# Second attention of a two-layer adaLN kernel: six paired groups of scores and maxima instead of seven, maxima half a batch further ahead, new orders on all engines

## The chip, the cores and the metric

The program runs on one core of one Trainium2 chip. The metric is device time in microseconds of one execution of the whole kernel; the profile is of one execution, taken by the hardware profiler. The engines are TensorE (PE; PEld is its weight load), VectorE (DVE), ScalarE (ACT), GpSimd (POOL) and SyncE (SP), which only issues DMAs here. GpSimd issues the indirect DMAs.

## What is computed

Two transformer layers over 32 sequences (batches) of 256 rows with 128 features, float32. Each layer is an adaLN-modulated causal attention of 16 heads of 8 features, followed by an adaLN-modulated mixture of 8 experts with the two best per row. Cut to the second layer's attention, on which the change works:

```python
h = _layernorm(x) * (1 + ca) + sa
qkv = h @ w_attn                       # (32, 256, 384)
att = einsum('bhqd,bhkd->bhqk', q, k) / sqrt(8)
att = where(causal, att, -inf);  att = softmax(att)   # needs each row's maximum or a bound
y = einsum('bhqk,bhkd->bhqd', att, v)
x = x + ga * (y @ w_proj)
h = _layernorm(x) * (1 + cb) + sb      # then router logits, top 2 and the experts
```

## The kernel before, in words

The kernel has four stages one after the other: attention 0, experts 0, attention 1, experts 1. Nothing is changed in the experts, and nothing that matters in attention 0.

**Software pipeline.** Both attentions use one loop, `steps`: it counts a step k from -4 to NB + 6, and each engine runs a hand-written list of stages in each step. `stage(n, work)` does `work` for batch k + n if that batch exists. Each engine works through its own list in order; semaphores tie the lists together. So the position of a stage in the list sets what is queued behind it.

**Attention 1, per batch.** GpSimd gathers the expert outputs of layer 0 (`gather_y`, four indirect DMAs), ACT weights them (`gate_y`), GpSimd adds them to the residual X (`combine_y`). VectorE takes the layernorm statistics and one Newton chain for inverse square roots (`step_roots`, `rsqrt`, three rounds of three links) and normalizes (`front_norm`). TensorE transposes (`transposed_h`), ACT scales it (`copy_h`), TensorE multiplies by the qkv weights, ACT copies q, k and v out (`copy_slots`), TensorE transposes q and k (`transposed_q`, `transposed_k`), ACT and VectorE copy them out of PSUM (`copy_qa` into QTx, `copy_k` into KTf).

**Maxima and scores.** Scores are computed in six chunks (two halves of heads, three kinds of block), each into PSUM banks 0 and 1, and ACT takes the exponential of 128x1024 values (L718). The maximum of each row of scores comes from a separate pass: six groups of matmuls into banks 2 and 3 with a causal part added (L973, L977, L982), each reduced by VectorE (`maxima`, L1382 and L1386). When all six maxima of a batch are there, q is transposed again with the maxima in a spare slot (`transposed_qm`, `copy_qm` into QTm), so that the scores come out less their maximum. `four_groups(b, c, m)` interleaves score chunk c of batch b with maximum m of batch b + 1. A score group waits for the exponential of the chunk in front of it, a maximum group for the reduction in front of it, as each has one pair of banks. Before, there are seven groups in a step: c = 0 alone, then (1, 0), (2, 1), (3, 2), (4, 3), (5, 4), then m = 5 alone.

**Behind the scores.** GpSimd masks the diagonal blocks of the exponentials (`mask`, L527), TensorE multiplies by v (`values`, L1006 and L1008), and the result goes through `copy_o`, `transposed_o`, `back_values`, `transposed_y`, `copy_y`, `projection`, `back_residual` and GpSimd's `residual`. Then come the second layernorm (`back_norm` on VectorE into hB, L1299; `back` on GpSimd, L541 and L542), the router logits, and a running top 2 and ranking for pairs of batches (`compare`, `count`, `choose`, `prefix`, `pick`, `place_rows`). GpSimd scatters the rows to the expert regions in DRAM (`scatter_h`, four indirect DMAs, L575).

GpSimd's `values` copies v into Vx; TensorE's `values(b, f, kind)` waits for `masked[f]`. GpSimd's `back(b)` waits for `xn2_ready`, which `back_norm(b)` raises.

## Time and profile before

| | us |
|---|---|
| median of 3 runs | 2183.91 |
| lowest and highest | 2170.39, 2185.13 |
| the profiled execution | 2178.59, its span 2176.5 |

| engine | busy us of the span | share |
|---|---|---|
| TensorE, matmuls | 1702.1 | 78% |
| VectorE | 1278.3 | 59% |
| GpSimd | 1088.1 | 50% |
| ScalarE | 1056.3 | 49% |

The span divides into set-up, attention 0 up to about 540 us, experts 0 up to 918, attention 1 from 920 to 1746, and experts 1. A share over the whole span mixes these stages, so the rows below are from attention 1. A row of a timeline gives the start in us, the duration, the engine, the line, and how many like instructions are merged. A bracket gives the idle time in front of it and who ended it.

### The profile page before, as it was taken

The numbers are of one execution on the slowest core, as the hardware profiler recorded it, in microseconds if no ns is written. First come the engines' busy times: TensorE is split into PE (matmuls) and PEld (weight loads), VectorE is DVE, ScalarE is ACT, GpSimd is POOL, SyncE is SP. The second block draws the span as 40 slices with busy tenths as digits, with TensorE's granted clock in tenths as the row PEclk, the third lists the DMA queues.
The fourth block names the chain that finished last, engine by engine and source line by source line (L and its number), as shares of the span: only waits on it lengthen the run. The fifth ranks groups of instructions, "written<-read, shape, count | busy, mean of one in ns | idle before, by whom it ended". The sixth has DMA issues, their size and how long they took to land. (4 is left out here: it accounts for less than half of the span.)

```text
span 2176.5 us, 47757 instructions
## 1 busy us (share of the span) xinstructions
PE 1702.1 (78%) x16481; PEld 1220.0 (56%) x16481; DVE 1278.3 (59%) x3638; ACT 1056.3 (49%) x1771; POOL 1088.1 (50%) x1392
## 2 busy tenths in 40 slices
PE   5888888872678999748888888888888549999990
PEld 2444444441368888625555555555555338888880
DVE  6888888877911221135677777777776513333337
ACT  3999999991712222114444444444443113333336
POOL 2555555551054444234657777777765523344430
PEclk7999999995589999959999999999999569999995
DMA  1011110101056666510001111111110166666657
GB/s 51 21 36 36 36 34 29 36 26 31 0 163 183 187 185 181 134 29 15 23 26 36 35 36 36 38 37 34 38 30 26 39 165 199 198 199 197 203 177 232
DMA packets 135125, 185.88 MB, mean 85 GB/s; under 512 B 17899, under 2 KB 108015, under 8 KB 134944
## 3 DMA queue, kind: packets, MB, share of 16 engines
q1 hardware_dynamic: 116576, 148.32, 22.1%
q0 software_dynamic: 17280, 34.64, 6.7%
q8 instruction: 110, 1.80, 0.4%
q10 hardware_dynamic: 1088, 0.53, 0.2%
q14 instruction: 71, 0.58, 0.1%
HBM read 146.49 MB, written 37.85 MB: 85 GB/s over the span
## 5 line engine op out<-in xcount | busy, mean ns | idle before, releaser
L527 POOL TENSOR_SCALAR_AFFINE_SELECT probs_all<-probs_all 128x512 f32<-128x512 f32 (+1 forms) x384 | 316.7, 832 | 378.2 <-ACT probs_all L715 220.6
L1179 PE MATMUL ps<-xT,probs_all 128*128 128x256 f32 x1136 | 283.9, 393 | 40.5 <-DMA probs_all<-exp 27.1
L718 ACT ACTIVATE probs_all<-ps 128x1024 f32<-128x1024 f32 x192 | 196.5, 1023 | 225.7 <-PE ps L962 123.4
L643 POOL DMA_INDIRECT y_dram<-yo,ids x142 | 139.4, 982 | 228.9 <-issue 196.9
L1179 PEld LDWEIGHTS ps<-xT,probs_all 128*128 128x128 f32 x1136 | 207.6, 193 | 82.2 <-issue 33.5
L1653 DVE COPY xT<-ps 128x256 f32<-128x256 f32 x142 | 60.3, 424 | 316.2 <-PE ps L1167 316.2
L1203 PE MATMUL ps<-probs_all,tanh 128*128 128x128 f32 x1704 | 213.5, 275 | 1.8 <-DVE yo L1674 1.2
L1203 PEld LDWEIGHTS ps<-probs_all,tanh 128*128 128x128 f32 x1704 | 207.0, 192 | 6.0 <-issue 1.5
L1382 DVE TENSOR_REDUCE QKx<-ps 128x4 f32<-128x1024 f32 x128 | 156.8, 1225 | 79.0 <-PE ps L982 77.9
L715 ACT ACTIVATE probs_all<-tanh 128x1024 f32<-128x1024 f32 x192 | 199.1, 1077 | 0.0
L962 PE MATMUL ps<-QT,KT_all 32*128 32x256 f32 x1024 | 152.3, 413 | 59.2 <-ACT probs_all L718 31.6
L706 ACT ACTIVATE tanh<-ps 128x1024 f32<-128x1024 f32 x192 | 188.5, 1055 | 6.6 <-PE ps L913 6.6
L816 ACT ACTIVATE tanh<-ps 128x1024 f32<-128x1024 f32 x71 | 72.7, 1023 | 243.5 <-PE ps L1203 225.4
L623 POOL DMA_INDIRECT xg<-h_dram,idx x142 | 136.0, 958 | 79.6 <-POOL idx L619 55.0
L1006 PE MATMUL ps<-probs_all,Vx 128*32 128x256 f32 x2048 | 159.1, 395 | 4.8 <-POOL probs_all L527 3.0
L973 PE MATMUL ps<-KT_all,QTa 32*128 32x256 f32 x1024 | 151.1, 414 | 10.9 <-DVE QKx L1382 5.8
L552 POOL DMA_INDIRECT yin<-y_dram,slots x128 | 123.7, 967 | 66.3 <-issue 34.4
L824 ACT ACTIVATE tanh<-ps,probs_all 128x256 f32<-128x256 f32 x142 | 59.5, 470 | 184.5 <-PE ps L1179 184.5
L962 PEld LDWEIGHTS ps<-QT,KT_all 32*128 32x128 f32 x1024 | 99.0, 192 | 88.5 <-ACT probs_all L718 47.5
L1386 DVE TENSOR_REDUCE QKx<-ps 128x8 f32<-128x1024 f32 x64 | 78.4, 1226 | 109.0 <-PE ps L982 109.0
L1189 PE MATMUL ps<-oT,probs_all 128*128 128x256 f32 x568 | 134.4, 379 | 0.1
L1189 PEld LDWEIGHTS ps<-oT,probs_all 128*128 128x128 f32 x568 | 102.5, 190 | 11.3 <-issue 0.3
(278 smaller groups left out, 3543.1 us busy)
## 6 DMA issues: line engine op xcount, KB each, us to landing
probs_all<-exp SPq DMA_DIRECT2D x71, 707.0 KB, 4.3
probs_all<-exp SPq DMA_DIRECT2D x71, 512.0 KB, 4.2
modB<-mod_dram SPq DMA_DIRECT2D x64, 192.0 KB, 3.2
xg<-x_dram SPq DMA_DIRECT2D x71, 130.0 KB, 3.6
y_dram<-yo SPq DMA_DIRECT2D x71, 128.0 KB
probs_all<-y_dram SPq DMA_DIRECT2D x32, 256.0 KB, 4.0
X<-x SPq DMA_DIRECT2D x32, 128.0 KB, 3.0
h_dram<-hB SPq DMA_DIRECT2D x32, 128.0 KB, 3.2
```

The lines of the kernel that those rows point to most:

```text
L527: nc.gpsimd.affine_select(out=v, in_=v, compare_op=ALU.is_ge, fill=0.0, base=0, pattern=[[0, v.shape[1]], [1, P]], channel_multiplier=-1). ...
L643: nc.gpsimd.indirect_dma_start(out=y_dram[1][:, :], out_offset=bass.IndirectOffsetOnAxis(ids[j % 8][:, s_:s_ + 1], 0), in_=yo[j % 4][:, s_ ...
L706: nc.scalar.activation(tanh[f][:, :], ps[:, 2 * f:2 * f + 2, :].rearrange("p a b -> p (a b)"), ACT.Tanh, scale=QK_SCALE / SOFTCAP).then_in ...
L715: nc.scalar.activation(dst, tanh[f][:, :], ACT.Exp, scale=SOFTCAP).then_inc(q["exp_done"][f], 1)
L718: nc.scalar.activation(dst, ps[:, 0:2, :].rearrange("p a b -> p (a b)"), ACT.Exp, scale=QK_SCALE).then_inc(q["exp_done"][f], 1)
L962: last = nc.tensor.matmul(ps[:, i, v * S:(v + 1) * S], KTf[b.parity][rows, 2 * kind + v, 0:P], QTm[b.parity][rows, kind * S:(kind + 1) * S ...
L973: nc.tensor.matmul(ps[:, 2 + i, v * S:(v + 1) * S], QTx[rows, kind_x * S + P:(kind_x + 1) * S], KTf[x.parity][rows, 2 * kind_x + v, :], st ...
L1006: last = nc.tensor.matmul(o, v[:, 0, :], probs[f][:, first:first + S], start=f == 0 and kind == 0, stop=False)
L1179: last = nc.tensor.matmul(o[:, f * ST:(f + 1) * ST], we[j.slot(4)][:, f * P:(f + 1) * P], xT[j.phase % 2][:, :], start=True, stop=True)
L1189: last = nc.tensor.matmul(ps[:, 6, g * ST:(g + 1) * ST], we[j.slot(4)][:, at:at + P], hz[j.phase % 2][:, f * ST:(f + 1) * ST], start=f == ...
L1203: last = nc.tensor.matmul(ps[:, bank, s_ * P:(s_ + 1) * P], hid[j.phase % 2][:, h0 + f * ST + s_ * P:h0 + f * ST + (s_ + 1) * P], we[j.slo ...
L1382: ins = V.reduce_max(QKs[:, b.parity, 1, 0, 8 * kind + 4 * half:8 * kind + 4 * half + 4, HD], ps[:, 2:4, :].rearrange("p r (v n) -> p (r v ...
```

## The change

- Six groups in a step: score chunk c of batch b goes with maximum (c + 3) mod 6, so chunks 0 to 2 go with maxima 3 to 5 of batch b + 1 and chunks 3 to 5 with maxima 0 to 2 of batch b + 2. `MAXIMA` is put in the order of the chunks, so both are always of one kind and of opposite halves.
- QTx has two buffers and K four (`KTr`), by batch number.
- Everything in front is one step earlier: gather_y and combine_y for batch k + 5, front_norm 4, transposed_h 3, transposed_q and copy_k 2. The loop begins at -5. scatter_h is for batch k - 6 instead of k - 7.
- `transposed_q` and `transposed_k` share a semaphore (tq_psum), `transposed_qm` has its own (tqm_psum).
- The Newton rounds are cut in two parts (one and two rounds), with a maximum between.
- The lists of TensorE, ACT, VectorE and GpSimd in attention 1 are set anew.

```diff
-        MAXIMA = ((1, 0), (1, 1), (0, 0), (0, 1), (0, 2), (1, 2))
+        MAXIMA = ((0, 0), (0, 1), (0, 2), (1, 0), (1, 1), (1, 2))
...
-            for k in range(-4, NB + 7):
+            for k in range(-5, NB + 7):
...
 # GpSimd's list
+                        stage(5, gather_y)
                         stage(0, mask, 0, 0)
-                        stage(4, gather_y)
+                        stage(1, values)
                         stage(0, mask, 0, 1)
+                        stage(5, combine_y)
                         stage(0, mask, 0, 2)
-                        stage(1, values)
-                        stage(4, combine_y)
+                        stage(-2, back)
                         stage(0, mask, 1, 0)
-                        stage(-2, back)
                         stage(0, mask, 1, 1)
                         stage(-1, residual)
                         stage(0, mask, 1, 2)
-                        stage(-7, scatter_h)
+                        stage(-6, scatter_h)
...
 # ScalarE
-                    wait(act, q["max_psum"], b.index(6, 0))
-                    nc.scalar.activation(QTx, ps[:, 4, :], ACT.Copy).then_inc(q["qa_ready"], 1)
+                    wait(act, q["max_psum"], b.index(6, -6))
+                    nc.scalar.activation(QTx[b.parity], ps[:, 4, :], ACT.Copy).then_inc(q["qa_ready"], 1)
...
                         stage(0, exponential, 0, 0)
-                        stage(1, copy_qa)
+                        stage(2, copy_qa)
+                        stage(0, exponential, 0, 1)
                         stage(-1, copy_o)
-                        stage(0, exponential, 0, 1)
-                        stage(2, copy_h)
                         stage(0, exponential, 0, 2)
-                        stage(2, copy_slots)
+                        stage(5, gate_y)
+                        stage(0, exponential, 1, 0)
                         stage(-1, copy_y)
-                        stage(4, gate_y)
-                        stage(0, exponential, 1, 0)
+                        stage(1, copy_qm)
                         stage(0, exponential, 1, 1)
+                        stage(3, copy_h)
+                        stage(0, exponential, 1, 2)
                         stage(-3, copy_h2)
-                        stage(0, exponential, 1, 2)
-                        stage(1, copy_qm)
+                        stage(3, copy_slots)
...
 # TensorE
-                def four_groups(b, c, m):
+                def four_groups(b, c):
...
-                    x = b.plus(1)
-                    scored, maximal = c is not None and b.exists(), m is not None and x.exists()
+                    m = (c + 3) % 6
+                    x = b.plus(1 + c // 3)
+                    scored, maximal = b.exists(), x.exists()
...
-                        four_groups(b, 0, None)
-                        stage(1, transposed_q)
+                        four_groups(b, 0)
+                        stage(-1, values, 1, 1)
+                        stage(2, transposed_q)
+                        four_groups(b, 1)
                         stage(-1, values, 1, 2)
-                        four_groups(b, 1, 0)
-                        stage(2, transposed_h)
+                        stage(2, transposed_k)
+                        four_groups(b, 2)
                         stage(-1, transposed_o)
                         stage(0, values, 0, 0)
-                        four_groups(b, 2, 1)
-                        stage(2, qkv_products, 0)
-                        stage(2, qkv_products, 1)
+                        four_groups(b, 3)
+                        stage(0, values, 0, 1)
                         stage(-1, transposed_y)
-                        four_groups(b, 3, 2)
-                        stage(0, values, 0, 1)
+                        stage(1, transposed_qm)
+                        four_groups(b, 4)
                         stage(-1, projection)
-                        four_groups(b, 4, 3)
                         stage(0, values, 0, 2)
+                        stage(3, transposed_h)
+                        four_groups(b, 5)
                         stage(-3, transposed_h2)
-                        four_groups(b, 5, 4)
+                        stage(3, qkv_products, 0)
+                        stage(3, qkv_products, 1)
                         stage(0, values, 1, 0)
-                        four_groups(b, None, 5)
-                        stage(2, transposed_k)
-                        stage(0, values, 1, 1)
                         stage(-4, prefix)
                         stage(-3, router_logits)
-                        stage(1, transposed_qm)
...
 # VectorE
+                        stage(1, maxima, 3, 4)
+                        stage(-4, compare)
+                        stage(1, maxima, 4, 5)
+                        stage(2, copy_k)
                         step_roots(b, 0)
+                        stage(1, maxima, 5, 6)
+                        stage(-1, back_values)
                         step_roots(b, 1)
-                        stage(3, front_norm)
-                        stage(1, maxima, 0, 1)
-                        stage(-1, back_values)
-                        stage(-2, back_norm)
-                        stage(1, maxima, 1, 2)
-                        stage(-4, compare)
-                        stage(1, maxima, 2, 3)
+                        stage(2, maxima, 0, 1)
+                        step_roots(b, 2)
                         stage(-4, count)
                         stage(-5, place_rows)
+                        stage(2, maxima, 1, 2)
                         stage(-1, back_residual)
-                        stage(1, maxima, 3, 4)
+                        stage(4, front_norm)
+                        stage(-2, back_norm)
+                        stage(1, clear_maxima)
+                        stage(2, maxima, 2, 3)
                         stage(-4, choose)
-                        stage(1, maxima, 4, 6)
-                        stage(2, copy_k)
                         stage(-3, back_logits)
                         stage(-4, pick)
-                        stage(1, clear_maxima)
```

## Rows read from the trace of the kernel before

**Rows 1.** Timeline of ACT: first exponentials of batch 0 and of batch 31.

```profile
982.18 1.02 ACT L718 ACTIVATE probs_all<-ps 128x1024 f32<-128x1024 f32 x1 [0.88 <-PE ps L962]
...
1687.95 1.02 ACT L718 ACTIVATE probs_all<-ps 128x1024 f32<-128x1024 f32 x1 [2.17 <-PE ps L962]
```

**Rows 2.** Busy by stretch: us, busy of each engine (count), PEclk, DMA, GB/s.

```profile
1000.00:1300.00 300.00, 253.32 (x3146) 162.61 (x3146) 214.32 (x538) 139.23 (x232) 196.10 (x247) 0.99 0.11 29
```

**Rows 3.** Timeline of PE over one batch: heads of groups, and the qkv products.

```profile
1301.01 1.13 PE L962 MATMUL ps<-QT,KT_all 32*128 32x256 f32 x8 [0.78 <-ACT QT L692]
...
1308.42 1.46 PE L888 MATMUL ps<-wqkv_sb,hT 128*128 128x384 f32 x4
...
1313.24 0.48 PE L962 MATMUL ps<-QT,KT_all 32*128 32x256 f32 x2 [0.49 <-ACT probs_all L718]
...
1316.12 0.38 PE L966 MATMUL ps<-QT,KT_all 32*128 32x128 f32 x2 [0.47 <-DVE QKx L1382]
...
1319.15 1.16 PE L977 MATMUL ps<-KT_all,QTa 32*128 32x128 f32 x16 [0.75 <-DVE QKx L1386]
```

**Rows 4.** Timeline of DVE over the same batch and the next.

```profile
1303.49 0.58 DVE L1287 TENSOR_TENSOR roots<-roots 128x4 f32<-128x4 f32 x1
...
1307.66 0.59 DVE L1299 TENSOR_SCALAR permB<-X,mvB,roots 128x128 f32<-128x128 f32 x2
...
1314.75 1.23 DVE L1382 TENSOR_REDUCE QKx<-ps 128x4 f32<-128x1024 f32 x1 [0.48 <-PE ps L982]
...
1320.88 1.23 DVE L1386 TENSOR_REDUCE QKx<-ps 128x8 f32<-128x1024 f32 x1 [1.79 <-PE ps L982]
1322.03 1.21 DVE L1372 TENSOR_TENSOR KT_all<-ps,own_rows 128x1024 f32<-128x1024 f32 x1
...
1335.34 0.48 DVE L1441 TENSOR_TENSOR tanh<-tanh,earlier 128x256 f32<-128x256 f32 x1
...
1336.46 0.41 DVE L1409 TENSOR_TENSOR attn<-ps,modB 128x256 f32<-128x256 f32 x1
```

**Rows 5.** Timeline of POOL over one batch.

```profile
1303.43 0.63 POOL L527 TENSOR_SCALAR_AFFINE_SELECT probs_all<-probs_all 128x512 f32<-128x512 f32 x1 [1.61 <-ACT probs_all L718]
1304.24 0.97 POOL L552 DMA_INDIRECT yin<-y_dram,slots  x1 [0.18 <-issue]
...
1309.07 1.69 POOL L527 TENSOR_SCALAR_AFFINE_SELECT probs_all<-probs_all 128x512 f32<-128x512 f32 x2
...
1315.51 0.68 POOL L541 TENSOR_TENSOR permB<-permB,modB 128x256 f32<-128x256 f32 x1
...
1318.57 1.09 POOL L527 TENSOR_SCALAR_AFFINE_SELECT probs_all<-probs_all 128x1024 f32<-128x1024 f32 x1 [0.33 <-ACT probs_all L718]
...
1323.72 0.97 POOL L575 DMA_INDIRECT x_dram<-permA,places  x1 [0.31 <-issue]
```

**Rows 6.** Timeline of POOL at the stage's start: the first combine.

```profile
928.54 0.72 POOL L562 TENSOR_TENSOR ycomb<-yin 128x256 f32<-128x256 f32 x1 [3.03 <-ACT yin L700]
```

**Rows 7.** Timeline of DVE and POOL together at the stage's end.

```profile
1724.09 0.90 DVE L1434 TENSOR_TENSOR tanh<-LG 128x256 f32<-128x256 f32 x1
1724.80 0.74 POOL L542 TENSOR_TENSOR permA<-permA,modB 128x256 f32<-128x256 f32 x1
1725.03 0.79 DVE L1441 TENSOR_TENSOR tanh<-tanh,earlier 128x256 f32<-128x256 f32 x1
```

**Rows 8.** Timeline of PE at the stage's start: first maximum, a later group.

```profile
950.70 2.08 PE L973 MATMUL ps<-KT_all,QTa 32*128 32x256 f32 x8 [5.06 <-ACT QTa L686]
...
983.92 0.80 PE L962 MATMUL ps<-QT,KT_all 32*128 32x256 f32 x2 [0.73 <-ACT probs_all L718]
...
985.94 0.61 PE L982 MATMUL ps<-causal,identb 128*128 128x256 bf16 x2
```

**Rows 9.** Busy by stretch at the stage's start, columns as in rows 2.

```profile
970.00:980.00 10.00, 7.59 (x44) 4.96 (x42) 4.11 (x6) 0.59 (x1) 0.00 (x0) 0.50 0.02 7
...
990.00:1000.00 10.00, 8.01 (x112) 4.29 (x108) 4.32 (x4) 6.01 (x10) 4.88 (x8) 1.00 0.04 9
```

More of the change, by code:

```diff
@@ L165, in adaln_kernel @@
         QTm = [QT[i][:, 0:4 * S].bitcast(f32) for i in range(2)]
-        QTx = QTa[:, 0:4 * S].bitcast(f32)
+        QTx = [QTa[:, i * 4 * S:(i + 1) * 4 * S].bitcast(f32) for i in range(2)]
+        KTr = [KT_all[:, i * 8 * S:(i + 1) * 8 * S].bitcast(f32).rearrange("p (v n) -> p v n", v=4) for i in range(4)]
         Vx = [sb(f"Vx{i}", [P, 2, H, 32]) for i in range(2)]
@@ L250, in adaln_kernel @@
             own = (("qk_psum", "hidden_ready", "slots_ready", "front_dve", "onehot_ready", "perm_ready", "perm_scaled", "perm_used"),
[L251 removed]
+                   ("tq_psum", "tqm_psum", "qa_ready", "k_ready", "max_psum", "max_done", "cleared",
                     "up_act", "z_ready", "mid_psum", "s_ready", "ids_ready", "ranking", "ranked", "tops_ready"))[l]
@@ L374, in step @@
                 def step(b, stage):
-                    stage(4, front_loads)
+                    stage(4 + l, front_loads)
                     stage(0, back_loads)
@@ L666, in copy_slots @@
                 def copy_slots(b):
-                    wait(act, q["tq_psum"], b.index(2, -2))
+                    wait(act, q["tqm_psum"], b.index(1, -1))
                     act.wait_ge(q["qkv_psum"], b.index(2, 2))
@@ L877, in transposed_h @@
                         wait(pe, q["qa_ready"], b.index(1, 0))
+                        wait(pe, q["qk_ready"], b.index(1, -1))
                     for t in range(2):
@@ L961, in four_groups @@
                                 rows = slice(64 * half + 32 * i, 64 * half + 32 * i + 32)
-                                last = nc.tensor.matmul(ps[:, i, v * S:(v + 1) * S], KTf[b.parity][rows, 2 * kind + v, 0:P],
+                                last = nc.tensor.matmul(ps[:, i, v * S:(v + 1) * S], KTr[b.index() % 4][rows, 2 * kind + v, 0:P],
                                                         QTm[b.parity][rows, kind * S:(kind + 1) * S], start=True, stop=True)
@@ L965, in four_groups @@
                                 rows = slice(64 * half + 32 * i, 64 * half + 32 * i + 32)
-                                last = nc.tensor.matmul(ps[:, i, v * P:(v + 1) * P], KTf[b.parity][rows, v, P:S],
+                                last = nc.tensor.matmul(ps[:, i, v * P:(v + 1) * P], KTr[b.index() % 4][rows, v, P:S],
                                                         QTm[b.parity][rows, (v // 2) * S + P:(v // 2 + 1) * S], start=True, stop=True)
@@ L972, in four_groups @@
                                 rows = slice(64 * half_x + 32 * i, 64 * half_x + 32 * i + 32)
[L973 to L974 removed]
+                                nc.tensor.matmul(ps[:, 2 + i, v * S:(v + 1) * S], QTx[x.parity][rows, kind_x * S + P:(kind_x + 1) * S],
+                                                 KTr[x.index() % 4][rows, 2 * kind_x + v, :], start=v == 0, stop=False)
                             if maximal and kind_x == 2:
                                 rows = slice(64 * half_x + 32 * i, 64 * half_x + 32 * i + 32)
[L977 to L978 removed]
+                                nc.tensor.matmul(ps[:, 2 + i, v * P:(v + 1) * P], QTx[x.parity][rows, (v // 2) * S:(v // 2) * S + P],
+                                                 KTr[x.index() % 4][rows, v, 0:P], start=v == 0, stop=False)
                     if maximal:
@@ L989, in transposed_qm @@
                     if b.plus(1).exists():
-                        pe.wait_ge(q["qkv_ready"], b.index(2, 4))
-                    slots_transposed(b, 0, 4, q["tq_psum"])
+                        pe.wait_ge(q["qa_ready"], b.index(1, 2))
+                    else:
+                        wait(pe, q["qk_ready"], b.index(1, 0))
+                    slots_transposed(b, 0, 4, q["tqm_psum"])
                 def values(b, f, kind):
@@ L1285, in rsqrt, with newton @@
                 c.link(V.tensor_scalar(r.bitcast(i32), i0.bitcast(i32), -1.0, float(MAGIC), ALU.mult, ALU.add))
-                for _ in range(3):
+                chain_n["n"] = n
+                newton(c, 1)
+            def newton(c, times):
+                r, v, i0, a = [roots[:, i, 0:chain_n["n"]] for i in range(4)]
+                for _ in range(times):
                     c.link(V.tensor_tensor(a, r, r, ALU.mult))
@@ L1303, in step_roots @@
                 def step_roots(b, part):
-                    if b.index() < -3 or b.index() >= NB + 2:
+                    if b.index() < -3 - l or b.index() >= NB + 2:
+                        return
+                    if part == 2:
+                        newton(chain["r"], 2)
+                        chain["r"].end()
                         return
@@ L1310, in step_roots @@
                         rsqrt(chain["r"], *sources)
-                        chain["r"].end()
                         return
-                    c = chain["r"] = Chain(dve, q["roots_dve"], ROOTS[l], lambda steps_, n_: b.index(steps_, 3 * steps_ + n_))
+                    c = chain["r"] = Chain(dve, q["roots_dve"], ROOTS[l], lambda steps_, n_: b.index(steps_, (3 + l) * steps_ + n_))
                     norms = []
-                    if b.plus(3).exists():
-                        f = b.plus(3)
+                    f = b.plus(3 + l)
+                    if f.exists():
                         if l == 0:
@@ L1389, in clear_maxima @@
                 def clear_maxima(b):
-                    dve.wait_ge(q["tq_psum"], b.index(2, 2))
+                    dve.wait_ge(q["tqm_psum"], b.index(1, 1))
                     V.memset(QKs[:, b.parity, :, 0, :, HD], 0.0).then_inc(q["cleared"], 1)
```

20 lines of the change are left out of this document (7 added, 13 removed).

## Prediction

> **What bounds the kernel now.** I read the page's busy shares first, then the busy time of each engine by stretch, the waits of the second attention, and the timeline of one of its batches on each engine. Only the second attention (920 to 1746 us) is touched in substance; the 32 first exponentials of its batches begin between 982.18 and 1687.95 us [rows 1], so its period is (1687.95 - 982.18) / 31 = 22.77 us. In a stretch of it TensorE is busy 84% at a granted clock of 0.99, VectorE 71%, GpSimd 65% [rows 2]. No engine is full, so the period is set by hand-overs. TensorE's timeline shows seven groups of scores and maxima in a period, with a stall in front of most: the first group (scores alone) waits 0.78 us for ACT's copy of q, the seventh (a maximum alone) 0.75 us for VectorE's reduction [rows 3]. The reader is to see one ring there: group, reduction of banks 2 and 3 by VectorE, next group. From 1313.24 to 1316.12 us it turns once, in 2.88 us: 1.51 us until the reduction starts at 1314.75, 1.23 us of reduction, 0.14 us to the next group [rows 3, 4]. A group with four 128-wide blocks starts its reduction after 1.73 us (1319.15 to 1320.88), so such a turn takes 3.1 us [rows 3, 4].
>
> **The change, part by part.**
>
> *Seven groups become six.* The lone first score chunk (1.13 us of TensorE at 1301.01 [rows 3], and its stall) goes beside a maximum. Matmul work per batch hardly falls: paired groups take 1.3 to 1.65 us of TensorE each, and I make it 18.8 us before (22.7 minus 3.9 of stalls) and 18.0 after.
>
> *The ring afterwards.* Let Gn be the start of the group of score chunk n. Five of six distances are turns of the ring: 4 x 2.88 + 3.1 = 14.6 us. The sixth, from G5 to the next batch's G0, holds more TensorE work than a turn: group 1.65, transposes of h2 0.4, the qkv products 1.29 (L888, 1308.42 to 1309.71), values 0.57, prefix and router logits 0.75: 4.7 us. Sum 19.3 us.
>
> *VectorE between reductions.* The next operation starts 1.14 us behind a reduction (1320.88, 1322.03) [rows 4], so 2.88 - 1.14 = 1.74 us of other work is free in a turn. The new order puts copy_k (1.13) and the statistics part of the roots (1.4) between maxima 4 and 5, where 2.0 us are free: +0.54. Between 5 and 0 stand back_values 0.79 and the first root steps 1.27: +0.32. Between 0 and 1 stand six Newton links of 0.20 us each and, by turns, count (1335.34 to 1336.46, 1.12 us) or place_rows (about 1.1) [rows 4]: +0.56. Compare adds 0.1 on the mean. The period by this ring is 19.3 + 1.5 = 20.8 us, and 20.3 while ranking has not begun. That would be 2.0 us a batch won.
>
> *GpSimd.* Here is the step that I think decides. back(b-2) now stands on GpSimd in front of mask(1,0), and back_norm(b-2), for which it waits, has moved on VectorE from behind the first reduction of the step to behind the one called maxima(2, 1, 2). Behind back on the same queue stand three masks, residual, four scatters, the four gathers of the next step and mask(0,0); for that mask waits values(0,0) on TensorE, and behind that stand G3, G4 and the very reduction from which back_norm follows. This is a loop through one whole period:
> - from that reduction's start to back_norm's end: 1.14 + residual product 0.34 + front_norm 0.64 + back_norm 0.59 (L1299) [rows 4] = 2.71, and about 0.17 to GpSimd's start;
> - back, a mask, residual, mask(1,2): before, 1315.51 to 1319.66 is 4.15 with 0.33 of waiting [rows 5]; with a second 0.61 mask that is 4.43;
> - scatters, from 1319.66 to 1324.69 (the last starts at 1323.72 and takes 0.97): 5.03 [rows 5]; gathers, 1304.06 to 1309.07: 5.01, plus 0.1 of issue gap behind another DMA; mask(0,0) 0.63 [rows 5];
> - values 0.15 + 0.57, then 1.51 to the reduction of maximum 0, then 1.14 + 1.2 + 1.1 = 3.45 to that of maximum 1.
>
> Sum: 2.88 + 4.43 + 5.03 + 5.1 + 0.63 + 0.72 + 1.51 + 3.45 = 23.75 us. This is 1 us over today's period and 3 over the ring, so nothing else in the step can hide it. Before, back_norm was early in the step (1307.66) and back came behind mask(1,0) at 1315.51 [rows 4, 5]: the loop had 7 us of slack. If W, the time between the reductions of maxima 0 and 1, were only a turn of the ring, the sum is 23.2.
>
> *What collides in W.* combine_y starts 3.03 us behind the last gather when GpSimd waits for it (landing, then ACT's gating) [rows 6], runs three additions and products of about 0.8 us each, and mask(0,2) (1.06) follows: GpSimd is busy from 3.03 to about 6.7 us behind the last gather. The six Newton links start 0.63 + 0.72 + 1.51 + 1.14 = 4.0 us behind that gather, in the middle. The trace of before shows what then happens: a Newton link of 0.16 us took 0.58 from 1303.49, while a mask ran from 1303.43 to 1304.06 [rows 4, 5], once in each batch; and at the end of the stage L1434 took 0.90 us and L1441, 0.48 us at 1335.34, took 0.79 beside GpSimd's L542: two held up in a row [rows 4, 7]. The first link then ends at 4.6, the second slips in front of the third combine operation, the third waits until 5.5, the fourth slips in, and one more waits for the mask until 6.8; count or place_rows takes it to 7.4 to 8.1, against 6.3 without collision. The loop becomes 24.9 to 25.6 us; I take 25.3.
> The Trainium skill, SBUF — State Buffer, section SBUF: two separate sides, says the read and write port pair that VectorE and GpSimd share is an exclusive lock held for the whole instruction, taken by VectorE operations with two SBUF inputs against a GpSimd one that reads SBUF; the trace agrees with its 0.58 against 0.16 us. By that rule the loop is 25.3, without it 23.75.
>
> *How many periods.* Scatters begin with step 6 and gathers end with batch 31, so the loop has both in 20 periods (b = 6 to 25). Without the scatters it is 18.7, without the gathers too, and the ring's 20.3 or 20.8 rules: 5 periods at 20.3 in front, 5 at 20.8 behind, and the first, partly at half clock, about 22 (24.1 before).
>
> *Front of the pipeline.* It is half a pass deeper. Before, the six maxima of batch 0 ran alone from 950.70 us on, mostly at a granted clock of 0.50 [rows 8, 9]. Now three of them run in one step (from about 958, since copy_h of batch 0 waits behind gate_y of batch 2 on ACT, until 950 by my count of three gather rounds from 920.8), and the next step has six again (3 of batch 0, 3 of batch 1) with qkv products at either end: at about 4 us for a cold turn (a group from 983.92 ends with its causal part at 986.55, 2.63 us later, against 1.47 warm) [rows 8] the first exponential comes at about 999, not 982: +17 us (bounds +8 if the clock rises early, +22). The tail loses 1 us.
>
> Other edits cost nothing: the second QTx and the four KT slots are the same copies elsewhere; splitting rsqrt issues the same links; the waits on tqm_psum and qk_ready end microseconds before they are asked for. In the first attention one empty step is added.
>
> **Sum**, against the profiled execution's 2178.6 us: 17 - 2 - 1 + 5 x (20.3 - 22.77) + 20 x (25.3 - 22.77) + 5 x (20.8 - 22.77) = 14 - 12.3 + 50.6 - 9.9 = +42 us: 2221. The median of the runs is 5.3 us above the profiled one: 2226.
>
> **Rivals.**
> 1. *The GpSimd loop without collisions* (23.75): 20 x 0.98 instead of 20 x 2.53, 31 us less: 2195. For it: the order of 0.1 us decides which operation goes first. Against it: GpSimd is busy nearly without gap where the links fall.
> 2. *The ring rules everywhere* (20.8), the other side: 20 x (-1.97) = -39 in place of +51: 2136. It needs GpSimd's stretch from back to mask(0,0) to be 3 us shorter than its 15.2, or back_norm to come earlier than I read it. It decides from a loop below 23.2: there the 20 periods win back the front. Against it: the indirect DMAs took 0.97 us wherever I looked [rows 5], and GpSimd waits for nothing in that stretch.
> 3. *TensorE's clock falls.* In the loop TensorE waits 3.8 us in one piece for mask(0,0), and in the rows of before it waits at most 0.78 us at a time [rows 3]. The stage shows both levels: 0.50 (1.2 GHz) from 970 to 980, where lone maxima keep TensorE busy 7.6 of 10 us, and 1.00 (2.4 GHz) from 990 on, behind the denser groups with scores [rows 9]. Cold, the stretch from values(0,0) to the reduction is 1.7 us longer, of which the collision takes back a part: loop about 26.3, and 2246; cold throughout, TensorE's own work is about 29 us a batch and the time 2310.
> The Trainium skill, TensorE: Matmul & The Clock Gate, section HAM oscillation, warns that idle gaps between bursts of matmuls bring the slower clock back; the row at 970 agrees, and whether 3.8 us suffice no row of before shows.
>
> **Chances.** Collision case 0.44; rival 1 0.20; rival 2 0.16; rival 3 0.17; others 0.03. The range that leaves out rival 2 and the far end of rival 3 is 2185 to 2262. One per cent, 22 us, is about what a measurement can tell here: faster 0.16, within 1% 0.21 (mostly rival 1), slower 0.63. The likeliest case alone spans 2210 to 2238.
>
> **What the new profile would show.** If I am right: GpSimd's L541 idle for VectorE's L1299; TensorE's L1006 idle for GpSimd's L527, some 3 to 4 us a batch; a period near 25 in the middle and near 20.5 at both ends; Newton links of 0.5 us and more, two or three a batch; six groups. TensorE's L973 waiting for L1382 with nothing on L1006 would mean the ring rules and I am wrong. A granted clock under 0.95 between 1100 and 1600 us would be rival 3.

## The result, and the profile of the changed kernel

| | before, us | after, us |
|---|---|---|
| median (4 runs each) | 2181.88 | 2231.56 |
| lowest and highest | 2170.39, 2185.13 | 2228.79, 2234.16 |
| the profiled execution | 2178.59 | 2232.3 |
| its span | 2176.5 | 2230.5 |

The changed kernel is slower by 2.4%: the ratio is 1.0237, its 95% interval 1.0197 to 1.0278. The forecast was 2226. The page of the changed kernel, its head, the row of the granted clock over 40 slices (each digit in tenths of full speed), and one group (line, engine, operation, count; busy us and mean ns; idle time in front and who ended it):

```profile
span 2230.5 us, 47812 instructions
PE 1713.4 (77%) x16480; PEld 1210.0 (54%) x16481; DVE 1324.5 (59%) x3651; ACT 1068.9 (48%) x1771; POOL 1084.4 (49%) x1392
...
PEclk7999999995599999759999998899999669999995
...
L1009 PE MATMUL ps<-probs_all,Vx 128*32 128x256 f32 x2048 | 171.1, 421 | 92.2 <-POOL probs_all L528 90.2
```

The shares are almost those of before, so they explain nothing. The last row does: the products with v (`values`, now L1009) wait 90 us for GpSimd's mask. Where the time lies is read from one operation that runs once a batch. These are the starts of `copy_o` for batches 0, 6, 26 and 31 in the changed kernel's ACT timeline, behind the first exponential of batch 0:

```profile
999.09 1.02 ACT L719 ACTIVATE probs_all<-ps 128x1024 f32<-128x1024 f32 x1
...
1021.49 0.60 ACT L727 ACTIVATE oT<-ps 128x512 f32<-128x512 f32 x1
...
1157.21 0.60 ACT L727 ACTIVATE oT<-ps 128x512 f32<-128x512 f32 x1
...
1666.97 0.60 ACT L727 ACTIVATE oT<-ps 128x512 f32<-128x512 f32 x1
...
1763.90 0.60 ACT L727 ACTIVATE oT<-ps 128x512 f32<-128x512 f32 x1 [3.48 <-issue]
```

The same four in the kernel before:

```profile
1007.72 0.60 ACT L726 ACTIVATE oT<-ps 128x512 f32<-128x512 f32 x1
...
1144.38 0.60 ACT L726 ACTIVATE oT<-ps 128x512 f32<-128x512 f32 x1
...
1599.12 0.60 ACT L726 ACTIVATE oT<-ps 128x512 f32<-128x512 f32 x1
...
1710.51 0.60 ACT L726 ACTIVATE oT<-ps 128x512 f32<-128x512 f32 x1 [3.13 <-PE ps L1008]
```

Differences of these starts give the whole account:

| stretch | before | after | change |
|---|---|---|---|
| up to copy_o of batch 0 | 1007.72 | 1021.49 | +13.8 |
| 6 periods, batches 0 to 6 | 22.78 each | 22.62 each | -1.0 |
| 20 periods, batches 6 to 26 | 22.74 each | 25.49 each | +55.0 |
| 5 periods, batches 26 to 31 | 22.28 each | 19.39 each | -14.4 |
| sum | | | +53.4 |

The spans differ by 54.0 us, so nothing else moved. The loss is the 20 periods that hold both scatters and gathers, as forecast, and a deeper front. One of these periods, on three engines. GpSimd (start, duration, idle in front and who ended it):

```profile
1330.07 1.10 POOL L528 TENSOR_SCALAR_AFFINE_SELECT probs_all<-probs_all 128x1024 f32<-128x1024 f32 x1
1331.32 1.04 POOL L576 DMA_INDIRECT x_dram<-permA,places  x1 [0.15 <-issue]
...
1336.50 0.98 POOL L553 DMA_INDIRECT yin<-y_dram,slots  x1 [0.30 <-issue]
...
1340.30 0.94 POOL L553 DMA_INDIRECT yin<-y_dram,slots  x1 [0.30 <-issue]
1341.26 0.64 POOL L528 TENSOR_SCALAR_AFFINE_SELECT probs_all<-probs_all 128x512 f32<-128x512 f32 x1
...
1344.17 0.72 POOL L563 TENSOR_TENSOR ycomb<-yin 128x256 f32<-128x256 f32 x1 [1.35 <-ACT yin L701]
...
1346.69 1.09 POOL L528 TENSOR_SCALAR_AFFINE_SELECT probs_all<-probs_all 128x1024 f32<-128x1024 f32 x1 [0.20 <-POOL X L566]
1352.31 0.69 POOL L542 TENSOR_TENSOR permB<-permB,modB 128x256 f32<-128x256 f32 x1 [4.52 <-DVE permB L1306]
...
1355.57 1.09 POOL L528 TENSOR_SCALAR_AFFINE_SELECT probs_all<-probs_all 128x1024 f32<-128x1024 f32 x1
```

TensorE, where that mask ends its wait:

```profile
1341.95 1.08 PE L1009 MATMUL ps<-probs_all,Vx 128*32 128x256 f32 x8 [3.79 <-POOL probs_all L528]
1342.96 0.80 PE L963 MATMUL ps<-QT,KT_all 32*128 32x256 f32 x2
```

VectorE, from the reduction of maximum 0 to `back_norm` (L1306):

```profile
1345.70 1.23 DVE L1392 TENSOR_REDUCE QKx<-ps 128x4 f32<-128x1024 f32 x1 [2.46 <-PE ps L983]
1346.84 0.96 DVE L1294 TENSOR_TENSOR roots<-roots 128x4 f32<-128x4 f32 x1
...
1349.52 1.23 DVE L1392 TENSOR_REDUCE QKx<-ps 128x4 f32<-128x1024 f32 x1
...
1351.62 0.60 DVE L1306 TENSOR_SCALAR permB<-X,mvB,roots 128x128 f32<-128x128 f32 x2
```

The loop closes: eight indirect DMAs from 1331.32 to 1341.24, then mask(0,0), then L1009 after a stall of 3.79 us, the group of maximum 0, two reductions, back_norm, and `back` (L542) after 4.52 us of idle, with the next scatters behind it. And this is the changed kernel's busy time by stretch (us, busy of PE, PEld, DVE, ACT, POOL with counts, granted clock, DMA share, GB/s), against 0.99 in [rows 2]:

```profile
1200.00:1560.00 360.00, 282.25 (x3401) 169.99 (x3403) 266.54 (x618) 158.65 (x256) 240.07 (x300) 0.91 0.12 33
```

So the clock fell as well, from 1.00 in the same 360 us of the kernel before. Both causes that the forecast kept apart are present.

### The profile page after: what moved, and what is told of

Same layout as the page of the kernel before. It is cut to its first block and busy times, and to the rows that moved or that the text cites. A ratio compares the mean times of both kernels' runs of the same rounds, so it can differ in the third digit from the quotient of the medians.

```text
span 2230.5 us, 47812 instructions
## 1 busy us (share of the span) xinstructions
PE 1713.4 (77%) x16480; PEld 1210.0 (54%) x16481; DVE 1324.5 (59%) x3651; ACT 1068.9 (48%) x1771; POOL 1084.4 (49%) x1392
## 5 line engine op out<-in xcount | busy, mean ns | idle before, releaser
L1009 PE MATMUL ps<-probs_all,Vx 128*32 128x256 f32 x2048 | 171.1, 421 | 92.2 <-POOL probs_all L528 90.2
L963 PE MATMUL ps<-QT,KT_all 32*128 32x256 f32 x1024 | 166.1, 446 | 34.4 <-DVE QKx L1392 23.4
L974 PE MATMUL ps<-KT_all,QTa 32*128 32x256 f32 x1024 | 169.0, 454 | 5.4 <-DVE QKx L1392 2.4
L1009 PEld LDWEIGHTS ps<-probs_all,Vx 128*32 128x32 f32 x2048 | 45.0, 112 | 167.0 <-POOL probs_all L528 133.0
L890 PE MATMUL ps<-wqkv_sb,hT 128*128 128x384 f32 x256 | 104.4, 533 | 16.0 <-ACT hT L664 16.0
```

The costliest lines, as they stand in the source:

```text
L963: last = nc.tensor.matmul(ps[:, i, v * S:(v + 1) * S], KTr[b.index() % 4][rows, 2 * kind + v, 0:P], QTm[b.parity][rows, kind * S:(kind + 1 ...
L974: nc.tensor.matmul(ps[:, 2 + i, v * S:(v + 1) * S], QTx[x.parity][rows, kind_x * S + P:(kind_x + 1) * S], KTr[x.index() % 4][rows, 2 * kin ...
L1009: last = nc.tensor.matmul(o, v[:, 0, :], probs[f][:, first:first + S], start=f == 0 and kind == 0, stop=False)
```

## The experiments

All are timed against the kernel before on the same chip. "Period" is the mean over batches 6 to 26, "first six" over batches 0 to 6, both from copy_o as above. "Max 0 to max 1" is the mean distance of those two reductions over batches 8 to 25. It holds whatever stretches that turn: held-up links of VectorE, a slow clock, or a wait of TensorE. For before, after and each run:

| | median us | ratio (95%) | first six | period | max 0 to max 1 |
|---|---|---|---|---|---|
| before | 2181.88 | | 22.78 | 22.74 | 2.96 |
| after | 2231.56 | 1.0237 (1.0197 to 1.0278) | 22.62 | 25.49 | 4.13 |
| e1 back behind the scatters | 2226.84 | 1.0216 (1.017 to 1.0262) | 23.10 | 25.44 | 4.76 |
| e2 back_norm earlier | 2204.44 | 1.0129 (1.0097 to 1.0161) | 22.60 | 24.36 | 5.10 |
| e3 more TensorE work | 2213.3 | 1.0174 (1.014 to 1.0207) | 22.62 | 24.98 | 4.69 |
| e4 no combine | 2192.37 | 1.0085 (1.0057 to 1.0112) | 20.50 | 24.82 | 3.47 |
| e5 gathers behind mask(0,0) | 2194.08 | 1.0081 (1.0051 to 1.0111) | 21.27 | 24.37 | 5.43 |
| e6 GpSimd's old order | 2185.63 | 1.0041 (1.0022 to 1.0059) | 20.51 | 24.01 | 4.42 |
| e7 the same, and VectorE | 2154.96 | 0.9898 (0.9868 to 0.9929) | 20.73 | 22.84 | 4.13 |
| e8 e3 and e4 | 2162.7 | 0.9937 (0.9912 to 0.9963) | 20.49 | 23.36 | 3.24 |
| e9 roots spread out | 2172.0 | 0.9977 (0.9961 to 0.9992) | 23.18 | 22.45 | 3.73 |
| e10 one edit to before | 2202.53 | 1.0117 (1.0094 to 1.014) | 22.60 | 24.04 | 4.39 |

### Which hand-over carries the loop: e1, e2

```diff
 # e1, GpSimd
-                        stage(-2, back)
                         stage(0, mask, 1, 0)
...
                         stage(-6, scatter_h)
+                        stage(-2, back)
 # e2, VectorE
                         step_roots(b, 2)
+                        stage(-2, back_norm)
                         stage(-4, count)
...
                         stage(4, front_norm)
-                        stage(-2, back_norm)
```

> Only GpSimd's back(b-2) is moved, from in front of mask(1,0) to behind scatter_h of the same step. Theory A (the loop back_norm, back, masks, scatters, gathers, mask(0,0), values(0,0), maxima 0 and 1 sets the period): back no longer waits, but scatters and gathers still stand between mask(1,2) and mask(0,0), and mask(1,2) waits for the last exponential, 3.8 us behind the reduction of maximum 1. Loop: 3.8 + 1.09 + 5.0 + 1.4 + 5.1 + 0.63 + 0.7 + 1.5 + 3.6 = 22.8 us in place of 25.5, so 20 x 2.7 = 54 us less: about 2178. GpSimd's wait of 4 to 5 us for back_norm is gone. Rival B (VectorE's own order, with its collisions, sets the period): the period stays at 25 and the time within 1% of the changed kernel's 2231.

> Only VectorE's back_norm(b-2) is moved, from behind the reduction of maximum 1 to right behind the last Newton links. Theory A: back starts some 3.5 us earlier against the reduction of maximum 0, until mask(1,2) waits for the last exponential: loop 22.0 to 22.5 us, 20 x 3.2 = 64 us less, about 2168. Rival B: VectorE has the same work in front of the reduction of maximum 2 and 0.6 us more in front of that of maximum 1, so the period stays at 25.5 or grows by 0.6: 2231 to 2243.

e1 missed: the period stayed at 25.44. GpSimd in one period of e1:

```profile
1382.65 1.09 POOL L528 TENSOR_SCALAR_AFFINE_SELECT probs_all<-probs_all 128x1024 f32<-128x1024 f32 x1 [1.43 <-ACT probs_all L719]
...
1388.83 0.69 POOL L542 TENSOR_TENSOR permB<-permB,modB 128x256 f32<-128x256 f32 x1
...
1395.25 0.64 POOL L528 TENSOR_SCALAR_AFFINE_SELECT probs_all<-probs_all 128x512 f32<-128x512 f32 x1
```

`back` (L542) no longer waits for VectorE, but mask(1,2) now waits for the last exponential (1.43 us), and behind it stand the same eight DMAs and mask(0,0): 12.6 us from the one mask to the other, with `back` now among them, against 11.2 in the changed kernel (1330.07 to 1341.26). TensorE's L1009 still waits 3.34 us there. So there is a second loop on the same stretch, through TensorE's groups and the exponentials, and in e1 it is hardly shorter: beside the first loop I had left it out, and in costing e1 I had used a full clock and no added collisions, where max 0 to max 1 rose to 4.76. e2 gives 1.1 of the 3 us that I expected. The reduction of maximum 0 at 1332.86 now comes 0.2 us behind the start of the combine (1332.64), where it came 1.5 us behind in the changed kernel (1345.70, 1344.17). So all three operations of the combine fall on the links, and max 0 to max 1 becomes 5.10, near the 5.0 that the forecast had for the changed kernel. Neither edit refutes the hand-over to `back`. I read them so, that it is one of two chains of like length over the eight DMAs; in the changed kernel the second has no `back` in it and would be some 1.4 us shorter, an estimate from the two distances between the masks. No run shows the two apart.

### The clock and the collisions: e3, e4, e8

```diff
 # e3, TensorE's transposed_o
-                    for t in range(2):
+                    for r_ in range(7 * 2 if l == 1 and 6 <= b.index() <= 25 else 2):
+                        t = r_ % 2
 # e4, GpSimd's combine_y; e8 has both
-                    c.link(nc.gpsimd.tensor_tensor(ycomb[:, :, :], both[:, 0], both[:, 1], ALU.add))
...
+                    c.link(of=3)
```

> In steps 7 to 26 TensorE repeats the four transposes of transposed_o seven times instead of once (the same data to the same place), 3.2 us of work in the place where it waits 3.8 us for mask(0,0). Theory C (of the loop's 25.5 us some 1.7 are TensorE's slow clock behind that wait): granted clock near 1.0 again, 1.5 us instead of 2.7 from the group to the reduction of maximum 0, period 23.8, 20 x 1.7 = 34 us less: about 2198. Rival D (the clock falls outside of the loop and costs nothing): period 25.5 and 2231. If the extra work is in the way itself, slower than 2231.

> Leaves out combine_y's three GpSimd operations in attention 1 (its semaphore is raised all the same), so X lacks the output of experts 0. GpSimd waits for back_norm afterwards anyway, so its own time is not the bound. Theory E (these operations hold up VectorE's Newton links by 0.65 us a period on the mean, and up to 1.5 in the five first periods): 20 x 0.6 + 5 x 1.5 = 20 us less: about 2212, and no link longer than 0.2 us but for masks. Rival F (no collision of weight): 2231. If GpSimd's total work were the bound, 20 x 2.4 = 48 us less: 2183.

> Both edits at once: TensorE repeats transposed_o's transposes in steps 7 to 26 and GpSimd's combine operations are left out (X lacks the output of experts 0). Warm alone gave 24.98 us a period, no combine alone 24.82, the changed kernel 25.49. Theory H (the clock and the collisions cover for each other: each alone gives little, since a group that ends earlier puts the Newton links into the combine operations): both together give the bare loop, 23.2 to 23.8 us, more than the two gains of 0.5 and 0.7 added. Additive rival: 24.3. Total 2192 less 20 x 1.2 = about 2170.

In the place of the stall, e3 repeats transposes whose result is the same. Busy by stretch of e3, then of e8, columns as before:

```profile
1200.00:1560.00 360.00, 306.68 (x3836) 206.43 (x3835) 268.84 (x633) 159.56 (x257) 245.46 (x304) 0.98 0.12 34
```

```profile
1200.00:1560.00 360.00, 319.21 (x4083) 215.25 (x4081) 267.44 (x675) 169.27 (x274) 229.00 (x280) 1.00 0.12 36
```

The clock is back at 0.98, and yet the period falls by only 0.5 us, since max 0 to max 1 grows from 4.13 to 4.69: from the start of values to the reduction of maximum 0 it is now 2.2 us, not 3.4 (means over batches 10 to 27), and the links fall on the combine again. Without the combine but cold (e4) the period falls by 0.7. Both together (e8) give 2.1, to 23.36. Were the two causes additive, e8 would be at 25.49 - 0.51 - 0.67 = 24.3. So slow clock and collisions cover for each other, each hiding part of what the other costs, and with both gone the bare sum of the forecast, 23.75, is within 0.4 us.

How much the collisions are is read from the grouped rows of VectorE, 1200 to 1560 us. The changed kernel:

```profile
L1294 DVE TENSOR_TENSOR roots<-roots 128x4 f32<-128x4 f32 x42 | 17.8, 424 | 1.0
L1295 DVE SCALAR_TENSOR_TENSOR roots<-roots 128x4 f32<-128x4 f32 x42 | 15.4, 368 | 1.4
```

e8, where the same two operations are L1292 and L1293, and the first operation of the roots is L1283:

```profile
L1283 DVE TENSOR_SCALAR roots<-mvF 128x2 f32<-128x2 f32 x16 | 12.7, 793 | 0.0
...
L1292 DVE TENSOR_TENSOR roots<-roots 128x4 f32<-128x4 f32 x45 | 8.6, 190 | 1.0
...
L1293 DVE SCALAR_TENSOR_TENSOR roots<-roots 128x4 f32<-128x4 f32 x45 | 7.3, 163 | 1.5
```

0.42 and 0.37 us against 0.19 and 0.16. So e8 has no collisions to speak of between maxima 0 and 1, but it is not free of them: L1283, in front of maximum 0, takes 0.79 us on the mean where 0.16 is its time alone. e4 also answers what ailed the first six batches: without the combine they take 20.50 us each, not 22.62. The forecast has 20.6 for the six (one of 22 and five of 20.3), though the first of e4, 19.3, is its shortest. e4 came to 2192.37, where I had expected 2212. In the profiles it gains 13.3 us in the 20 periods (12 expected) and 12.7 in the first six (7.5 expected for five), and 10.6 more by copy_o of batch 0 (1010.92 against 1021.49), a gain in front that I had not counted.

### GpSimd's order: e5, e6, e10

```diff
 # e5 moves gather_y behind mask(0,0) and nothing else. e6, shown here, has the whole list of before
-                        stage(5, gather_y)
                         stage(0, mask, 0, 0)
-                        stage(1, values)
+                        stage(5, gather_y)
                         stage(0, mask, 0, 1)
-                        stage(5, combine_y)
                         stage(0, mask, 0, 2)
-                        stage(-2, back)
+                        stage(1, values)
+                        stage(5, combine_y)
                         stage(0, mask, 1, 0)
+                        stage(-2, back)
 # e10: in the kernel before, the reverse edit
+                        stage(4, gather_y)
                         stage(0, mask, 0, 0)
-                        stage(4, gather_y)
```

> Only GpSimd's gather_y is moved, behind mask(0,0) instead of in front of it. The run with back at the end kept a period of 25.4: mask(1,2), waiting for the last exponential, scatters, gathers and mask(0,0) made a second loop. Theory A2 (what costs are the gathers between mask(1,2) and mask(0,0)): mask(0,0) comes 5.1 us earlier and TensorE's wait of 3.8 us in front of values(0,0) goes; the next limit is mask(0,1), now behind the gathers, for which values(0,1) waits in front of G4. Period 22 to 22.8, 20 x 3 = 60 us less than the changed kernel: about 2172. Rival B2 (GpSimd's queue is as long either way, the wait only moves to mask(0,1)): period 25 and 2220 to 2231.

> GpSimd's whole list in the order of the kernel before (mask(0,0), gathers, mask(0,1), mask(0,2), values, combine, mask(1,0), back, mask(1,1), residual, mask(1,2), scatters), all else as changed. Theory A2: both loops are cut; what is left is the ring with VectorE's surplus (20.8), plus back's wait for back_norm, plus collisions: period 21.4 to 22.3, 20 x 3.6 = 72 us less than the changed kernel, about 2160, a little under the kernel before. Rival G (six groups and VectorE's new order are themselves no gain): 2177 or more.

> The kernel before with one edit: GpSimd's gather_y in front of mask(0,0) instead of behind it. The loop in the old order: mask(1,2) 1.09, scatters 5.0, gathers 5.1, mask(0,0) 0.6, values(0,0) 0.7, then 11.3 us from the group of score chunk 2 to the end of the last exponential and 0.2 to GpSimd: 24.0 us in place of 22.8. About 20 periods x 1.2 = 25 us slower than the kernel before: 2200 against 2175, a few us more if the granted clock falls. Rival (the old order has slack for it, as the seven groups are slower): no change, 2175.

e10 puts the suspected order alone into a kernel that has seven groups, the old depth and the old VectorE list. It costs 1.3 us a period, 20 periods long and not in the first six (22.60), and 25.0 us in all (2202.53 against 2177.57 on that chip). Forecast were 24.0 and 2200. Its waits, 1200 to 1560 us (total, times, longest), show the wait of values for the mask, which the kernel before has nowhere in that stretch:

```profile
PE ps L1006 <- POOL probs_all L527: 27.8, 15, 3.0
```

Against it stands the same row of the changed kernel:

```profile
PE ps L1009 <- POOL probs_all L528: 59.2, 29, 4.1
```

The 4.39 us from max 0 to max 1 in e10 are this wait, as values(0,0) stands between those two groups there, and not held-up links. So four scatters and four gathers between mask(1,2) and mask(0,0) are enough to make the loop. e5 takes the gathers out of it in the changed kernel: 1.1 us a period, less than the 3 expected, since max 0 to max 1 grows to 5.43, the most of all runs. That is not the links either, which took 0.15 or 0.16 us each in the turn shown below. TensorE waits there for mask(0,1), now behind the gathers, and then for an exponential (means over batches 10 to 27: 1.0 and 0.9 us), and VectorE waits for TensorE. One such turn, PE and then DVE, and e5's busy by stretch:

```profile
1370.22 0.64 PE L1009 MATMUL ps<-probs_all,Vx 128*32 128x256 f32 x8 [1.63 <-POOL probs_all L528]
...
1375.63 1.23 DVE L1392 TENSOR_REDUCE QKx<-ps 128x4 f32<-128x1024 f32 x1 [2.65 <-PE ps L983]
```

```profile
1200.00:1560.00 360.00, 298.67 (x3600) 186.14 (x3592) 262.86 (x652) 163.08 (x270) 252.38 (x311) 0.90 0.12 34
```

The clock is as low as in the changed kernel, though TensorE's longest wait in that stretch is only 1.9 us, and in e10 it is 1.00 with waits of up to 3.0. So the clock does not hang on the one long stall alone. What this slow clock costs e5 was not measured.

e6 takes 1.5 us and gives the first six their 20.5, so with GpSimd's new order undone the loss is 0.41% in place of 2.37%. It missed 2160, as max 0 to max 1 is still 4.42: what is left was then looked for on VectorE.

### Can the six groups win: e7, e9

```diff
 # e7 and e9, GpSimd: as e6. e7, VectorE
                         stage(-4, compare)
+                        stage(-5, place_rows)
                         stage(1, maxima, 4, 5)
...
                         step_roots(b, 2)
-                        stage(-4, count)
-                        stage(-5, place_rows)
+                        stage(-2, back_norm)
                         stage(2, maxima, 1, 2)
                         stage(-1, back_residual)
                         stage(4, front_norm)
-                        stage(-2, back_norm)
+                        stage(-4, count)
 # e9, VectorE: every part of the roots one slot earlier, both norms behind maximum 0
-                        step_roots(b, 0)
+                        step_roots(b, 1)
                         stage(1, maxima, 5, 6)
                         stage(-1, back_values)
-                        step_roots(b, 1)
+                        step_roots(b, 2)
                         stage(2, maxima, 0, 1)
+                        stage(-2, back_norm)
+                        stage(4, front_norm)
...
                         stage(2, maxima, 2, 3)
+                        step_roots(b.plus(1), 0)
```

> GpSimd's list as in the kernel before; on VectorE back_norm behind the last Newton links, place_rows behind compare, count behind front_norm. Theory A2 with the ring: no turn has more than 0.54 us too much, GpSimd's own work is 19.9 us, period 20.8 to 21.5; 20 x 4.3 = 86 us less than the changed kernel, about 2140 to 2150, faster than both. If collisions rule instead (links beside combine whatever the order), 22.3 and 2165.

> GpSimd's list as in the kernel before, and VectorE's roots spread out of the way: the statistics part for the next step behind the reduction of maximum 2 (the turn with most room), the first part behind copy_k, the second behind back_values; back_norm and front_norm between maxima 0 and 1, count between 1 and 2, place_rows behind compare. Theory: of the 22.8 us of the run with both lists changed, about 1.5 are Newton links held up by combine_y and surplus between maxima 4 and 5; with the links gone from there the reductions of maxima 0 and 1 are 3 us apart, not 4, and the period is 21.3 to 21.8. 20 x 1.2 = 24 us under that run: 2130 to 2140. Rival (GpSimd's list, 19.9 us of work and its waits, is the bound at 22.8): 2155.

e7 is faster than both kernels: 2154.96 us, ratio 0.9898. Its period, 22.84, is the old one. The win is in the first six periods (12.3 us) and the last five (12.9), less 11.4 for the front and 2.1 in the middle: 11.8 us. The two profiles differ by 17.0, and the rest lies behind copy_o of batch 31. The runs spread there from 460 to 467 us, so I do not put that part down to the edit. The ring's 20.8 is still not reached: max 0 to max 1 is 4.13, and the collisions have found another operation. VectorE of e7, grouped, 1200 to 1560 us:

```profile
L1285 DVE TENSOR_SCALAR roots<-mvF 128x2 f32<-128x2 f32 x15 | 18.8, 1252 | 0.0
```

The first operation of the roots, on two elements a partition, takes 1.25 us on the mean, beside the pair of masks behind the gathers. One such case on VectorE:

```profile
1420.94 1.52 DVE L1285 TENSOR_SCALAR roots<-mvF 128x2 f32<-128x2 f32 x1
```

and what GpSimd does at that time:

```profile
1420.75 1.68 POOL L528 TENSOR_SCALAR_AFFINE_SELECT probs_all<-probs_all 128x512 f32<-128x512 f32 x2
```

e9 tried to get the links away from the combine, and missed its 2130 to 2140. The links did move, but what stands beside the combine now is the norms, 1.08 and 1.02 us in place of 0.59:

```profile
1352.21 1.08 DVE L1306 TENSOR_SCALAR permB<-X,mvB,roots 128x128 f32<-128x128 f32 x2
1353.32 1.02 DVE L1306 TENSOR_SCALAR hF<-X,mvF,roots 128x128 f32<-128x128 f32 x2
```

The period gains 0.4 us over e7, and the first six lose 2.4 each. Most of that loss stands between the reductions of maxima 4 and 5, which are 5.64 us apart in batches 3 to 7, against 3.77 in e7. The first Newton links are now there, beside the pair of masks behind the gathers, VectorE and then GpSimd:

```profile
1095.18 1.62 DVE L1295 SCALAR_TENSOR_TENSOR roots<-roots 128x4 f32<-128x4 f32 x1
```

```profile
1095.09 1.69 POOL L528 TENSOR_SCALAR_AFFINE_SELECT probs_all<-probs_all 128x512 f32<-128x512 f32 x2
```

## Why the prediction held, and where it did not

The forecast was 2226 and the runs gave 2231.56. Its sum, against the profiled execution, was +42 us, and +53.7 came. About half of that gap does not show in the medians, by luck: the forecast added 5.3 us, as the median of before lay that far above its profiled execution, and the median of the changed kernel lies 0.7 below its own. By its own steps:

- **The GpSimd loop** held in place, count and size: 25.49 us in 20 periods, against 25.3. `back` waits for L1306, L1009 for the mask, and e10 shows the DMA stretch as a cause by itself. That the loop must close through `back` is not shown: e1, without that hand-over, has 25.44 by a chain that the forecast did not have. The term is 4 us short.
- **What makes up the 25.3** did not hold. In the period shown, from back_norm's reduction on: 2.79 to `back`, 4.35 to the end of mask(1,2), 10.09 to mask(0,0), 0.69 to L1009, 1.01 to the group, 2.74 to the reduction, 3.82 to the next: 25.49. The step "What collides in W" wanted 25.3 - 20.3 = 5.0 for the last and got 3.82 here, 4.13 on the mean. "Values 0.15 + 0.57, then 1.51" wanted 2.23 and got 1.01 + 2.74 = 3.75, as the clock fell: with it back at 0.98 (e3) this is 2.2 on the mean. Two errors, of -1.2 and +1.5, cancel here. With the clock back at 0.98 the last turn is longer: e3 has 4.69.
- **Rival 3, the clock,** was written as another case with its own 26.3. It is no alternative: stall and slow clock came with the loop, and took back more of the collisions than I allowed. Why the clock fell is not settled, as e5 has 0.90 without such a stall. The sign that I had named, a granted clock under 0.95, is there. With the Trainium skill, TensorE: Matmul & The Clock Gate, section HAM oscillation, which says that idle gaps between bursts bring the slow clock back, this trace agrees: 0.91 with a stall of 3.79 us, against 1.00 in the same stretch of before, where no wait is over 1.1.
- **Rival 1, the loop without collisions,** is near what e8 is, where the links between maxima 0 and 1 run free: 23.36 against 23.75.
- **Rival 2, the ring everywhere,** failed at the stretch that it needed to be 3 us shorter; where the ring does rule, behind the loop, it was near the forecast: of the last five periods three took 20.2 us on the mean, against 20.8. The other two, 17.3 and 18.9, come when no maxima are left (the last reduction is at 1730.20), which the sum had not counted. So the five were 19.39, and 4.6 us more were won than in the sum.
- **The step that failed** is "20.3 while ranking has not begun": the first six took 22.62, and 13.4 us of the expected win did not come (with the one period of 22 among the six). I had let collisions act only inside the loop. The links between maxima 5 and 0 of one early step, VectorE in the changed kernel:

```profile
1048.67 0.72 DVE L1285 TENSOR_SCALAR roots<-mvB 128x2 f32<-128x2 f32 x1
1049.42 0.17 DVE L1286 TENSOR_SCALAR roots<-roots 128x4 int32<-128x4 int32 x1
1049.62 0.58 DVE L1287 TENSOR_SCALAR roots<-roots 128x4 int32<-128x4 int32 x1
1050.24 0.16 DVE L1294 TENSOR_TENSOR roots<-roots 128x4 f32<-128x4 f32 x1
1050.44 1.04 DVE L1295 SCALAR_TENSOR_TENSOR roots<-roots 128x4 f32<-128x4 f32 x1
```

  GpSimd beside them:

```profile
1047.84 0.72 POOL L563 TENSOR_TENSOR ycomb<-yin 128x256 f32<-128x256 f32 x1 [2.75 <-ACT yin L701]
1048.64 0.72 POOL L564 TENSOR_TENSOR ycomb<-ycomb,modG 128x256 f32<-128x256 f32 x1
1049.44 0.74 POOL L566 TENSOR_TENSOR X<-X,ycomb 128x256 f32<-128x256 f32 x1
1050.38 1.09 POOL L528 TENSOR_SCALAR_AFFINE_SELECT probs_all<-probs_all 128x1024 f32<-128x1024 f32 x1 [0.20 <-POOL X L566]
```

  Max 5 to max 0 is 4.63 us on the mean of batches 1 to 6, 3.49 in e4 without the combine. That is 1.1 of the 2.1 us a period between 22.62 and 20.50. Most of the rest is in the next two turns (over batches 2 to 7, max 0 to max 1 3.33 against 3.02 and max 1 to max 2 3.56 against 3.12). Without scatters GpSimd is early, so the combine meets the earlier part of the roots. The lock that the forecast cited from the Trainium skill, SBUF — State Buffer, section SBUF: two separate sides, fits both places: in the late period L1294 (from 1346.84) ends within 0.02 us of the mask from 1346.69, and here the three long operations (L1285, L1287, L1295) end within 0.03 us of L564, L566 and the mask. But L1285 and L1287 have one tensor input, which is not the case that the forecast quoted. That section names a two-port mode of VectorE beside it, and no row shows the mode in which they ran.
- **The front**: the first exponential began at 999.09, forecast about 999. The first period behind it, to the first exponential of batch 1 at 1017.67, took 18.6 us, where the sum has about 22 (24.1 before). So by copy_o of batch 0 only 13.8 us of the 17 are left.

The misses together, by the stretches of copy_o: 13.4 (first six) + 4.4 (the 20 periods, at 2.75 for 2.53) - 4.6 (last five) - 3.2 (front) + 1.3 (all that is behind, where 1 less was forecast) = 11.3, which is 53.7 - 42.4, the sum before it was rounded. Right in the place of the loss and near in total, the forecast was saved in part by errors of opposite sign.

## What to carry to other kernels

Before moving a stage in a software pipeline, draw each loop that leads through one engine's queue and back through the others, with every DMA issue in it: e10 shows that one swap of a mask with four gathers costs 1.2%, though no engine was full in that kernel. Price collisions wherever small operations of VectorE can meet GpSimd's, for every stage of the pipeline and not only the one that is expected to bind. And treat two costs in one loop as able to cover for each other: remove them singly and together, as either run alone here (0.5 and 0.7 us) would have named neither.

## What was not expected of the hardware

- An operation of VectorE on 2 or 4 elements a partition, 0.16 us alone, often took 0.5 to 1.1 us beside GpSimd's masks and additions, and up to 1.77 beside a pair of masks (e6, L1285 at 1175.63). The moves tried here only changed which one pays (e7: L1285 at 1.25 us on the mean; e9: the norms and, early, the first links).
- The mean granted clock from 1200 to 1560 us lay between its two levels, at 0.91, with one stall of up to 4.1 us in a period, and repeated transposes in that stall brought it to 0.98. The longest stall does not tell it: with stalls of at most 3.0 us e10 stayed at 1.00, and with at most 1.9 us e5 had 0.90.
